# Attention stacks by way of HBM: one load for each later head in place of twelve copies

### Which function is being tuned?

```python
q = (query @ Wq).reshape(b, sq, 32, 16).transpose(0, 2, 1, 3)
k = (key @ Wk).reshape(b, sk, 8, 16).transpose(0, 2, 1, 3)
v = (value @ Wv).reshape(b, sk, 8, 16).transpose(0, 2, 1, 3)
k = jnp.repeat(k, 4, axis=1)
v = jnp.repeat(v, 4, axis=1)
scores = jnp.einsum('bhqd,bhkd->bhqk', q, k) * 16 ** -0.5
out = jnp.einsum('bhqk,bhkd->bhqd', jax.nn.softmax(scores, axis=-1), v)
return out.transpose(0, 2, 1, 3).reshape(b, sq, 512) @ Wo
```

### What was edited?

The stacks of heads 0 and 1 are built as before. Then six transfers write the stacks of all eight heads to a tensor in HBM, `kq_stacks` of shape (6, 128, 2560) in bf16, 3.93 MB: three of query parts, three of key parts (a key part that stands in several pairs is read once for each). SyncE waits until all six have landed. From head 2 on, a head's stack (96 rows of 5 KB, 0.49 MB) comes from there by one transfer. The loads for later stages keep their order behind head 2's stack.

```diff
+KQ_DIRECT = 2
...
-            for i in range(1, SLOTS):
+            for i in range(1, KQ_DIRECT):
                 stack_q(i, ld_kq[i])
                 stack_k(i, ld_kq[i])
+            for n, count in ((0, 3), (3, 2), (5, 1)):
+                sp.dma_start(d["kq"][n:n + count, :, KCOLS:].rearrange("c p n -> p c n"),
+                             parts[:, 0:count, KCOLS:]).then_inc(kq_staged, 16)
+            for n, part in ((0, 0), (3, 1), (5, 2)):
+                sp.dma_start(d["kq"][n:n + 3 - part, :, 0:KCOLS].rearrange("c p n -> p c n"),
+                             parts[:, part:part + 1, 0:KCOLS].to_broadcast([P, 3 - part, KCOLS])
+                             ).then_inc(kq_staged, 16)
+            def load_stack(i):
+                sp.dma_start(kq[0:KROWS, i % SLOTS], d["kq"][:, HD * i:HD * i + HD, :].rearrange(
+                    "c r n -> c r n")).then_inc(ld_kq[i % SLOTS], 16)
+            sp.wait_ge(kq_staged, 6 * 16)
+            for i in range(KQ_DIRECT, SLOTS):
+                load_stack(i)
             sp.dma_start(par[:], d["par"]).then_inc(ld_par, 16)
...
             for i in range(SLOTS, KVH):
                 sp.wait_ge(scores, NKB * (i - 2))
-                stack_q(i, ld_kq[i % SLOTS])
-                stack_k(i, ld_kq[i % SLOTS])
+                load_stack(i)
...
-                    turns = t * KQ_LOADS + (KQ_LOADS * ((u + 2) // SLOTS + 1)
-                                            - (KQ_LOADS - KQ_REST) * ((u + 2) % SLOTS == 0))
+                    turns = t * 16 + (16, KQ_REST + 16, KQ_LOADS + 16)[u]
```

More of the change, by code:

```diff
@@ L217, in build @@
         ld_kq = [sem(f"ld_kq{s}") for s in range(SLOTS)]
+        kq_staged = sem("kq_staged")
         ld_kq_early, ld_ctx0 = sem("ld_kq_early"), [sem("ld_ctx0a"), sem("ld_ctx0b")]
@@ L1406 @@
     d["cs"] = nc.dram_tensor("cs_parts", (P, CPARTS, P), BF16).ap()
+    d["kq"] = nc.dram_tensor("kq_stacks", (len(PAIRS), P, KCOLS + QCOLS), BF16).ap()
     d["out"] = nc.dram_tensor("out", (1, P, DM), F32, kind="ExternalOutput").ap().rearrange("a b c -> (a b) c")
```

### What did one profiled run look like?

How to read it: one execution, slowest core, us unless ns; L and a number is a source line. 1 busy time by engine, 2 the same in 40 slices (tenths; PEclk the granted TensorE clock), 3 DMA queues, 4 the chain that set the end, 5 groups by cost and what they waited for, 6 DMA issues and landing times.

```text
span 440.3 us, 8072 instructions
## 1 busy us (share of the span) xinstructions
PE 399.6 (91%) x2696; PEld 281.0 (64%) x2696; DVE 331.9 (75%) x544; ACT 273.6 (62%) x461; POOL 138.6 (31%) x91
## 2 busy tenths in 40 slices
PE   8999988999999799998997989999999999887694
PEld 3688222222222279896895978988788898645474
DVE  2565885888881169969779697878969787887897
ACT  1321874878777237796666867767796776742472
POOL 2400000000000000047264472844447283274651
PEclk9999998999999999999998999999999999998988
DMA  8712797844400005966555866587585753900000
GB/s 310 278 29 56 240 319 245 309 134 137 135 0 1 1 0 202 379 242 241 195 194 196 284 250 228 191 305 269 196 278 214 269 191 118 429 26 0 1 0 24
DMA packets 12268, 78.33 MB, mean 178 GB/s; under 512 B 3832, under 2 KB 5240, under 8 KB 7128
## 3 DMA queue, kind: packets, MB, share of 16 engines
q1 hardware_dynamic: 12248, 78.07, 50.0%
HBM read 73.76 MB, written 0.36 MB: 168 GB/s over the span
## 4 chain that ended last, share of the span: by engine, by line
PE 42%; DVE 23%; issue 14%; ACT 9%; DMA 5%; POOL 4%; SPq 2%; DVEq 1%; ACTq 0%; POOLq 0%
PE ps L1189 8%; PE ps L1059 6%; DVE arena_b L778 6%; PE ps L1025 5%; PE ps L1048 4%; DVE arena_b L818 4%; PE ps L1013 3%; PE ps L1315 3%; POOL arena_b L424 3%; PE ps L980 2%; PE ps L1222 2%; DVE arena_b L815 2%; DMA wo<-in_wout 2%; ACT L588 2%; DVE sqs L824 2%
## 5 line engine op out<-in xcount | busy, mean ns | idle before, releaser
L698 DVE TENSOR_REDUCE small<-ps 128x1 f32<-128x1024 f32 x64 | 76.9, 1222 | 22.4 <-PE ps L1025 20.6
L514 ACT ACTIVATE arena_a<-ps 128x512 f32<-128x512 f32 x128 | 68.6, 601 | 19.5 <-PE ps L1048 18.5
L430 POOL TENSOR_TENSOR wo_low<-wo,wo_high 128x1024 fp32r<-128x1024 f32 x23 | 61.5, 2688 | 33.8 <-ACT wo_high L564 33.8
L1189 PE MATMUL ps<-xT,wg 128*128 128x128 f32 x576 | 67.1, 275 | 0.0
L1189 PEld LDWEIGHTS ps<-xT,wg 128*128 128x128 f32 x576 | 65.7, 192 | 0.0
L1189 PE MATMUL ps<-xT,wx 128*128 128x128 f32 x512 | 59.2, 276 | 0.0
L1189 PEld LDWEIGHTS ps<-xT,wx 128*128 128x128 f32 x512 | 57.8, 192 | 1.2 <-issue 1.2
L778 DVE SCALAR_TENSOR_TENSOR arena_b<-arena_b,cpar 128x128 f32<-128x128 f32 x168 | 46.1, 346 | 0.0
L1048 PE MATMUL ps<-arena_b 98*128 98x512 bf16 x128 | 41.6, 386 | 2.7 <-ACT arena_b L496 0.7
L1025 PE MATMUL ps<-arena_b 96*128 96x512 bf16 x128 | 38.4, 382 | 2.5 <-DMA arena_b<-arena_b 2.5
L1048 PEld LDWEIGHTS ps<-arena_b 98*128 98x128 bf16 x128 | 12.0, 97 | 43.9 <-ACT arena_a L514 30.0
(11 more groups left out here) (137 smaller groups left out, 668.2 us busy)
## 6 DMA issues: line engine op xcount, KB each, us to landing
wx<-in_wx SPq DMA_DIRECT2D x8, 2048.0 KB, 7.8
wg<-in_wg SPq DMA_DIRECT2D x8, 2048.0 KB, 7.7
wo<-in_wout SPq DMA_DIRECT2D x8, 2048.0 KB, 7.7
we<-in_we SPq DMA_DIRECT2D x8, 1024.0 KB, 9.9
arena_a<-in_ctx SPq DMA_DIRECT2D x3, 1024.0 KB, 11.4
arena_b<-arena_b SPq DMA_DIRECT2D x42, 64.0 KB, 2.4
wg<-in_wbc SPq DMA_DIRECT2D x1, 2048.0 KB, 12.6
wo<-in_wbc SPq DMA_DIRECT2D x1, 2048.0 KB, 9.5
```

Of the source, the lines that this page charges most:

```text
L430: pool.tensor_tensor(wo_l[:, 2 * q:2 * q + 2], wo_v[:, 2 * q:2 * q + 2], wo_h[:, 2 * q:2 * q + 2], ALU.subtract).then_inc(wol_ready, 1)
L514: act.activation(pb[:, b % 8], ps[:, score_bank(s, b), :], ACT.Exp, scale=SCALE).then_inc(probs, 1)
L698: dve.tensor_reduce(mx[:, c:c + 1], ps[:, 2 * (c % 2):2 * (c % 2) + 2, :], AX.XY, ALU.max).then_inc(row_maxed, 1)
L1189: last = pe.matmul(ps[:, banks + b // HB, P * (b % HB):P * (b % HB) + P], w[:, b, k], xT[:, k], start=k == 0, stop=k == KC - 1)
```

### What were the times without the change?

| what | us |
| --- | --- |
| time, median of 3 runs (438.27 to 441.06) | 438.36 |
| span of the profiled execution | 440.3 |
| TensorE busy | 399.6 (91%) |
| VectorE busy | 331.9 (75%) |
| DMA landing of the 2 MB `wg<-in_wbc` load, from its issue | 12.6 |
| DMA landing of a 64 KB stack copy, median | 2.4 |

### What was expected?

TensorE was taken to set the pace where the change acts. Head 3's stack at 76.5 us against 67.4 takes in head 2's 7 us delay: net +9 us, so 447 us, 8 times in 10 between 441 and 454.

### Did it help?

Change in run time: +3.3%.

The changed kernel takes 453.81 us (452.97 to 455.83) against 439.34 us before (438.27 to 441.06). The ratio is 1.0326, with a 95% interval from 1.0272 to 1.0379. The profiled execution took 452.97 us, its span is 451.2 us.

A forecast was written before the change was run, and what follows sets the result against it.

The forecast's parts named there:

- The path: SyncE's queue: staging, head 2's stack 7 us late, nine loads from 57.5 us, head 3's stack at 76.5; net +9 us.
- The staging's rate: Writing 3.93 MB of stacks to HBM: about 250 GB/s, an estimate between 176 and 414, so 16 us.
- the strongest way to a faster kernel: Staging and nine loads at 414 GB/s, no head 3 wait, about 436 us; chance 0.04 over 1% faster, 0.16 within 1%.
- the load's own time: Stack loads from HBM: head 2's lands near 60 us after staging ends near 57; head 3's 1 us behind `wg`.
- the staging's end: In SyncE's queue: staging starts near 39 us, takes 16 us and 2 us of landing, and ends near 57.
- The bound on the gain: At TensorE's stack waits: the twelve copies cost at most head 3's 2.5 us wait; removing later heads' copies frees only SyncE.

### Why was the prediction right in its direction and short in its size?

**The main cause.** The change is slower because the stacks' way through HBM stands in SyncE's queue ahead of everything else. With the six transfers that write the stacks to HBM (the staging) and the wait for them left out, and zeros loaded as the stacks of heads 2 to 7, the kernel took 444.46 us in place of 453.13. Attention, counted from the first stack copy to the start of the next projection, took 140.31 us in place of 153.84, 13.5 us less; in the kernel before it takes 141.30. With the change SyncE stood 9.3 us at the wait, the nine loads for later stages began at 54.58 us in place of 46.4, and head 3's stack, behind them, came to TensorE at 79.50 in place of 67.41 us. A second cause lies in the load itself: read as 6 by 16 rows it ran on six of the 16 DMA engines. With the layout in HBM alone changed, so that it is one access of 96 rows on sixteen engines, attention took 6.6 us less and the kernel 447.13 in place of 453.13 us.

**Slower, by way of head 3.** The forecast was 447 us, in a range from 441 to 454; the median is 453.81, at the upper edge of the range, 14.5 us more than before where about 9 were forecast. The path was named rightly: staging, then head 2's stack, then the loads for later stages, then head 3's stack behind the 2 MB load `wg`. Both waits are in the trace, 7.7 us for head 2 (7 were forecast) and 4.3 us for head 3. That the first comes so close is luck: the staging ended 3.4 us earlier than was said, and the load behind it took 4.5 us longer. When the changed kernel was traced again, the two waits were 8.8 and 2.3 us.

**The staging's rate was set too low.** It was put at 250 GB/s and to end near 57 us. It moved 390 GB/s in the stretch from 42 to 47 us and ended at 53.6. So far the strongest way to a faster kernel came true, its rate of 414 nearly reached. The rest did not follow: head 2's stack came 7.5 us later, and the nine loads took 17.7 us from the first issue to `wg`'s landing, about as in the kernel before (18.3), where they were to drain at 414 GB/s.

**The step that failed: the load's own time.** Head 2's stack was given 3 us from the staging's end, and head 3's 1 us behind `wg`. The runs showed 7.5 us and 7.1 us. No working was given for these two terms, and nothing in the forecast counted how many DMA engines carry such a load of 0.49 MB. The trace shows six; with 96 rows outermost it shows sixteen, and then head 2's load took 4.1 us and head 3's was there 2.3 us behind `wg`. The Trainium skill, page "DMA: Bandwidth & Descriptors", section "Why a DMA increments its semaphore by 16 and not by 1", says that such a transfer runs on the largest number of engines, up to 16, that divides the slowest dimension of both sides, which gives 6 for 6 and 96, and 16 for 96 and 96. The six and the sixteen engines in the trace agree with it. The staging's end set too late and the load's time set too short worked against each other: head 3's stack was forecast for 76.5 us and came at 79.5, and with the staging's true end the forecast would have been further off.

**The clock was left out.** Around its two waits TensorE's granted clock was 0.65 and 0.67, then 0.69 and 0.62, in stretches of 5 us; before there was one such stretch, at 0.66. From head 3's first matmul to the end of attention it took 172.13 - 79.50 = 92.6 us, and 158.68 - 67.41 = 91.3 before: 1.4 us that no term held. The longer time at the low clock would account for them; it was not tried by itself.

**The bound on the gain was too low.** Twelve copies for one load were said to be worth at most the one wait of 2.5 us. With neither the staging nor the narrow load, attention took 3.8 us less than before: the wait, and probably the low clock around it, which was not tried by itself.

**What stays open.** How the staging's 9 to 13 us divide between SyncE's stop and the 3.93 MB that fill the DMA engines meanwhile was not tried. The engines were full for much of the stop (a share of 1.02 from 42 to 47 us), so loads issued without the stop would probably have found them busy.

### What carries over to other kernels?

Before many small copies are replaced by a way through HBM, ask what the copies cost on the critical path (here one wait of 2.5 us) and what the store, its wait and the load put ahead of the next thing in the same queue (here the store and its wait alone 9 to 13 us). Read a transfer's slowest dimension on both sides: the same 0.49 MB, laid out as 96 rows in place of 6 by 16, took 4.1 us in place of 7.5, with no other edit. Where two waits follow each other, the time at which the second one ends shows how late the queue is, and it takes the first one in: in two traces of the changed kernel the waits were 7.7 and 4.3 us, then 8.8 and 2.3, and head 3's stack was used at 79.5 in both.

### What was not expected of the hardware?

Behind attention, in stages that the change doesn't touch, the profiled execution of before took 440.3 - 158.68 = 281.6 us and that of after 451.2 - 172.13 = 279.1 us. The windows of before show the granted clock fall there twice:

```profile
206.00:214.00 8.00, 7.46 (x33) 5.71 (x34) 7.09 (x26) 4.16 (x10) 1.62 (x3) 0.79 0.47 177
...
230.00:238.00 8.00, 5.52 (x20) 4.17 (x18) 7.85 (x15) 5.83 (x14) 5.06 (x2) 0.80 0.71 262
```

The stretches of after that answer to them keep the full clock:

```profile
219.50:227.50 8.00, 7.53 (x48) 6.49 (x49) 7.01 (x26) 4.15 (x10) 1.62 (x3) 1.00 0.62 220
...
243.50:251.50 8.00, 6.56 (x32) 4.85 (x31) 8.00 (x21) 5.79 (x14) 3.41 (x2) 1.00 0.72 262
```

The kernel without the staging had such falls too (0.79 from 206 to 214 us), and there these stages took 442.0 - 159.08 = 282.9 us. The other three traces (the changed kernel again, and the other layout with and without the staging) had none, and there they took 279.1 to 280.0 us. So with the falls go some 2 to 4 us of a single execution's time. That the low clock is the whole of this difference was not shown, nor why it falls in some traces and not in others. It fits that the spans of the two profiled executions differ by 10.9 us only, while attention ends 13.45 us later.
